# V of the last two chunks moved between the attention's first pairs, chunks taken in turn, and two feed-forward waits moved

## What was changed

Chunks go in the order 0, 4, 1, 5, 2, 6, 3, 7, so that chunks with and without Q alternate. The last two taken (3 and 7) get no V groups in that stage; their transposed activations and V's scales stay in memory, V's weights are loaded again into four ring buffers, and their 8 groups (128 matmuls) become items `vf` in `fill[5]` to `fill[48]`, with ScalarE scaling them out of PSUM. To make room, the attention's small buffers are views of the memory that the first two stages used; Wo's first four pieces are loaded only when the 8 groups are done. In the feed-forward part `res_store` is issued ahead of the next load, and after the first down units `w_diff(Q1)` is made earlier into the other of its two buffers, while `w_diff(Q1 + 1)` moves one unit later.

```diff
@@ feed-forward, SyncE
+                        if kind_f[U - 1] == "d":
+                            res_store(U - 1)
                         if U + 1 in task_at:
                             bg_load(U + 1)
-                        if kind_f[U - 1] == "d":
-                            res_store(U - 1)
@@ feed-forward, VectorE: w_diff
-                        elif U == Q1:
+                        elif U == Q1 + 1:
                             v.wait_ge(s_rs[1], 16 * 8)
...
-                        v.tensor_tensor(sum2[U % 2][:].rearrange("p a b c -> p (a b c)"),
+                        v.tensor_tensor(sum2[(U + (U >= Q1)) % 2][:].rearrange("p a b c -> p (a b c)"),
@@ feed-forward, VectorE: the loop over units
                             w_diag(U)
+                            if U == Q1 + 1:
+                                w_diff(U)
...
                                 w_rows(U + 1)
-                                if U == Q1:
-                                    w_diff(U)
-                                w_diff(U + 1)
+                                if U != Q1:
+                                    w_diff(U + 1)
...
                                 w_rows(U + 1)
+                                w_diff(U + 1)
@@ Q/K/V stage
+        seq = [0, 4, 1, 5, 2, 6, 3, 7]
         for c in range(8):
             base[c] = len(pieces2)
-            pieces2 += list(range(24 if c < 4 else 8))
-            groups += [("k", c, h) for h in range(4)] + [("v", c, t) for t in range(4)]
-            if c < 4:
+            pieces2 += [k for k in range(24 if c % 2 == 0 else 8) if c < 6 or not 4 <= k < 8]
+            groups += [("k", c, h) for h in range(4)]
+            if c < 6:
+                groups += [("v", c, t) for t in range(4)]
+            if c % 2 == 0:
                 groups += [("q", c, h) for h in range(16)]
@@ attention
+    for k in range(64):
+        fill[5 + k * 20 // 64].append(("vf", 0, k))
+        fill[25 + k * 24 // 64].append(("vf", 1, k))
...
+            pp = [XBf[:, 1024 * i:1024 * (i + 1)] for i in range(4)]
...
@@ attention, SyncE
+                    e.wait_ge(s_qs[1], 32)
+                    for k in range(4):
+                        e.dma_start(out=ring[k].rearrange("p a b -> p (a b)"), in_=tern[4 + k]
+                                    ).then_inc(s_vw[k], 16)
...
+                    e.wait_ge(s_vm, 8)
+                    for k in range(4):
                         wo_load(k)
@@ attention, TensorE: beside
+                        elif kind == "vf":
+                            h, dt = k // 16, k % 16
+                            if (c, h) == (0, 0) and dt % 4 == 0:
+                                t.wait_ge(s_vw[dt // 4], 16)
+                            wt = ring[dt // 4].rearrange("p a b -> p (a b)")
+                            mm = t.matmul(pm[b][:], cqT[c][:, dt, h * 128:(h + 1) * 128],
+                                          wt[:, (dt % 4) * 512:(dt % 4 + 1) * 512],
+                                          start=(dt == 0), stop=(dt == NDT - 1))
@@ attention, ScalarE, behind the exponent of pair n
+                        for kind, c, k in fill[n]:
+                            if kind == "vf" and k % 16 == 15:
+                                b, tl = bank_of[("vf", c, k // 16)], v_tile[4 * c + k // 16]
+                                a.wait_ge(s_vm, 4 * c + k // 16 + 1)
+                                a.activation(vaug[:, tl, :, 0:128], ...
```

More of the change, by code:

```diff
@@ L209, in build_program @@
     keep = ExitStack()
[L210 to L214, removed]
+    XBf = sb("keep", [128, 34816], BF16, keep)[:]
+    XB = XBf[:, 0:28672].rearrange("p (a b c) -> p a b c", b=8, c=512)
+    sum1 = XBf[:, 28672:30720].rearrange("p (a b c) -> p a b c", b=8, c=128)
+    sum2a = XBf[:, 30720:32768].rearrange("p (a b c) -> p a b c", b=8, c=128)
+    xqb = XBf[:, 32768:34816]
     kring = [XBf[:, 2048 * i:2048 * (i + 1)].rearrange("p (a b) -> p a b", b=128)
@@ L437, in tail_of @@
                         t.wait_ge(s_i2, quad_no[V])
-                        product(bank(V, "11")[:], sum2[V % 2][:, 1], P5, False, True)
+                        product(bank(V, "11")[:], sum2[(V + (V >= Q1)) % 2][:, 1], P5, False, True)
                         t.wait_ge(s_sd, seed_no[(V, "H")])
-                        product(bank(V, "22")[:], sum2[V % 2][:, 0], P4, False, True)
+                        product(bank(V, "22")[:], sum2[(V + (V >= Q1)) % 2][:, 0], P4, False, True)
                     t.wait_ge(s_const, 16 * 7)
@@ L966, in build_program @@
     vaug = sb("vaug", [128, 32, NKV, VW], BF16, kv_stack, side="right")
+    kxqT1 = sb("k_xqT1", [128, NDT, 512], BF16, keep)[:]
+    stokv = sb("k_stokv", [128, 32], F32, keep)
     def phase_kvq():
         groups, pieces2, base, pend = [], [], {}, []
+        seq = [0, 4, 1, 5, 2, 6, 3, 7]
         for c in range(8):
             base[c] = len(pieces2)
-            pieces2 += list(range(24 if c < 4 else 8))
-            groups += [("k", c, h) for h in range(4)] + [("v", c, t) for t in range(4)]
-            if c < 4:
+            pieces2 += [k for k in range(24 if c % 2 == 0 else 8) if c < 6 or not 4 <= k < 8]
[3 more added lines that the diff above has]
+            if c % 2 == 0:
                 groups += [("q", c, h) for h in range(16)]
@@ L977, in phase_kvq @@
         for c in range(8):
-            pend += [gidx[("k", c, h)] + 1 for h in range(4)] + [gidx[("v", c, 3)] + 1] * 4
-            if c < 4:
+            pend += [gidx[("k", c, h)] + 1 for h in range(4)]
+            if c < 6:
+                pend += [gidx[("v", c, 3)] + 1] * 4
+            if c % 2 == 0:
                 pend += [gidx[("q", c, h)] + 1 for h in range(16)]
@@ L988, in phase_kvq @@
         for c in range(8):
-            for p in ((4, 10, 16, 22) if c < 4 else ()):
+            for p in (() if c % 2 else (4, 10, 16, 22) if c < 6 else (2, 7, 12, 17)):
                 G = gidx[("k", c, 0)] + p
@@ L1008, in phase_kvq @@
             wob = xqb
-            xqT = [kxqT0, sb("k_xqT1", [128, NDT, 512], BF16, st)[:]]
+            xqT = [kxqT0, kxqT1]
             xqt, csr, dg = kxqt, kcsr, kdg
@@ L1014, in phase_kvq @@
             stokf = sb("k_stokf", [128, 32], F32, st)
-            stokv = sb("k_stokv", [128, 32], F32, st)
             ptr = [ps(f"k_ptr{i}", [128, 1024], BF16, st) for i in range(2)]
@@ L1024, in xq_load @@
                             e.wait_ge(s_tr, 2 * (tl - 3))
-                        e.dma_start(out=xqt[tl % 4], in_=xq_scr[tl]).then_inc(s_xq[tl % 4], 16)
+                        e.dma_start(out=xqt[tl % 4], in_=xq_scr[4 * seq[tl // 4] + tl % 4]).then_inc(s_xq[tl % 4], 16)
                     def q_store(c):
                         e.wait_ge(s_ad, rope_no[("q", c, NH - 1)] + 1)
-                        e.dma_start(out=q_scr[4 * c:4 * c + 4].rearrange("b p f -> p b f"),
-                                    in_=qst[c % 2].rearrange("p b h q -> p b (h q)")
-                                    ).then_inc(s_qs[c % 2], 16)
+                        e.dma_start(out=q_scr[2 * c:2 * c + 4].rearrange("b p f -> p b f"),
+                                    in_=qst[c // 2 % 2].rearrange("p b h q -> p b (h q)")
+                                    ).then_inc(s_qs[c // 2 % 2], 16)
                     e.wait_ge(s_bs, 16 * len(tq_no))
@@ L1036, in _ @@
                     for c in range(8):
-                        ng = 24 if c < 4 else 8
+                        ng = (24 if c % 2 == 0 else 8) - (4 if c >= 6 else 0)
                         for k in range(ng):
@@ L1042, in _ @@
                                 e.dma_start(out=ring[n % 6].rearrange("p a b -> p (a b)"),
-                                            in_=tern[k]).then_inc(s_w[n % 6], 16)
+                                            in_=tern[pieces2[n]]).then_inc(s_w[n % 6], 16)
                             if c + 1 < 8:
@@ L1047, in _ @@
                                         xq_load(4 * (c + 1) + j)
-                        if 1 <= c <= 4:
+                        if c % 2:
                             q_store(c - 1)
-                        if c == 5:
+                        if c == 6:
                             e.wait_ge(s_qs[0], 32)
@@ L1053, in _ @@
                                 e.dma_start(out=qb[p], in_=q_scr[order[p]]).then_inc(s_aq[p], 16)
[L1054 to L1059, removed]
                 @block.tensor
@@ L1104, in _ @@
                         else:
-                            n = base[c] + (h if m == "k" else 8 + h)
+                            n = base[c] + (h if m == "k" else (8 if c < 6 else 4) + h)
                             t.wait_ge(s_w[n % 6], 16 * (n // 6 + 1))
@@ L1142, in _ @@
                         pos = G - gidx[("k", c, 0)]
-                        ng = 24 if c < 4 else 8
+                        ng = (24 if c % 2 == 0 else 8) - (4 if c >= 6 else 0)
                         if m == "v":
-                            tl = 4 * c + h
+                            tl = 4 * seq[c] + h
```

(81 more changed lines are left out.)

## The computation

```python
xn = layernorm(x)                              # x: 4 x 4096 x 2048
q, k, v = bitlinear(xn, Wq), bitlinear(xn, Wk), bitlinear(xn, Wv)   # 16 heads, 4 KV heads, d = 128
# bitlinear: weights to {-1,0,1} * scale, activations to 8 bits per row
p = softmax(where(causal, -inf, rope(q) @ rope(k).T / sqrt(128)))
attn = bitlinear(p @ v, Wo)
ffn = ((silu((xn @ gate_w.T) * gate_s) * ((xn @ up_w.T) * up_s)) @ down_w.T) * down_s  # 5632 wide
return x + attn + ffn
```

## The kernel as it stood

| what | profile |
|---|---|
| profiled execution, span of its slowest core | 3025.09 us, 3023.5 us |
| TensorE busy | 2906.8 us (96%) |
| VectorE, ScalarE, GpSimd busy | 1562.7, 1127.0, 442.3 us |
| Q/K/V stage, first to last matmul | 1742.1 to 2223.4 us |
| attention, first 50 pairs | from 2225 us to about 2301 us |
| 2250 to 2300 us: TensorE, VectorE, ScalarE busy | 35.13, 41.16, 26.06 us of 50 |
| granted clock 2250 to 2300, 2265 to 2275 us | 0.82, 0.51 |
| exponent of one pair, ScalarE | 1024 ns |
| V out of PSUM, ScalarE | 687 ns |
| rope on one group, VectorE | 692 + 693 + 683 ns |
| rope's sum for K, GpSimd | 1269 ns |
| store of a chunk's Q, 2048 KB | 13.0 us to landing |
| TensorE's waits in the Q/K/V stage, longest | 1.9 us |

### Its profile

How to read it: one execution, slowest core, us unless ns; L and a number is a source line. 1 busy time by engine, 2 the same in 40 slices (tenths; PEclk the granted TensorE clock), 3 DMA queues, 4 the chain that set the end, 5 groups by cost and what they waited for, 6 DMA issues and landing times. The chain is left out here.

```text
span 3023.5 us, 48453 instructions; the slowest of 8 cores (3010.6 to 3023.5 us)
## 1 busy us (share of the span) xinstructions
PE 2906.8 (96%) x17014; PEld 1484.5 (49%) x17348; DVE 1562.7 (52%) x2232; ACT 1127.0 (37%) x1228; POOL 442.3 (15%) x508
## 2 busy tenths in 40 slices
PE   5999999999999999999999999999988999999997
PEld 3444444444444444444444444444445566666663
DVE  6677665545436666665434355556347434332321
ACT  4222223233122323322222211222346668788870
POOL 0000011000001011010000023333110221111114
PEclk9999999999999999999999999999999999999999
DMA  7888887688878777876899666779721554433338
GB/s 171 168 174 174 179 157 150 146 188 175 189 173 187 164 151 166 182 166 150 181 210 220 158 226 233 264 256 330 251 95 50 147 130 116 106 95 82 82 78 242
DMA packets 138137, 510.97 MB, mean 169 GB/s; under 512 B 15664, under 2 KB 16048, under 8 KB 122544
## 3 DMA queue, kind: packets, MB, share of 16 engines
q0 software_dynamic: 49392, 158.88, 33.9%
q1 hardware_dynamic: 82176, 317.52, 31.8%
q10 hardware_dynamic: 6336, 31.46, 3.1%
HBM read 566.52 MB, written 79.69 MB: 214 GB/s over the span
## 5 line engine op out<-in xcount | busy, mean ns | idle before, releaser
L1460 ACT ACTIVATE a_pp<-a_psc 128x1024 bf16<-128x1024 f32 x544 | 554.7, 1024 | 157.8 <-PE a_psc L1432 133.7
L494 PE MATMUL f_pb<-hdnT,f_raw 128*128 128x512 bf16 x2756 | 607.1, 379 | 3.2
L494 PEld LDWEIGHTS f_pb<-hdnT,f_raw 128*128 128x128 bf16 x2816 | 274.9, 98 | 328.5
L1411 PEld LDWEIGHTS a_pv<-vaug,a_pp 128*128 128x128 bf16 x4352 | 293.2, 99 | 157.8 <-issue 49.1
L1411 PE MATMUL a_pv<-vaug,a_pp 128*128 128x129 bf16 x4352 | 343.9, 222 | 21.7 <-DVE a_pp L1563 11.5
L421 PE MATMUL f_pb<-xnB,f_sum 128*128 128x512 bf16 x1345 | 321.5, 379 | 1.6
L1432 PE MATMUL a_psc<-qw,kT 128*128 128x512 bf16 x974 | 304.5, 385 | 9.9 <-ACT a_pp L1460 2.4
L421 PE MATMUL f_pb<-xnB,f_raw 128*128 128x512 bf16 x1333 | 305.6, 379 | 1.4
L554 ACT ACTIVATE f_arena<-f_pb,c_gs 128x512 bf16<-128x512 f32 x133 | 90.8, 686 | 468.6 <-PE f_pb L421 448.4
L321 POOL DMA_DIRECT2D f_raw<-gu_w x174 | 107.6, 619 | 952.7 <-PE f_pb L421 844.0
L421 PEld LDWEIGHTS f_pb<-xnB,f_sum 128*128 128x128 bf16 x1376 | 134.6, 98 | 162.4
(11 more groups left out here) (135 smaller groups left out, 3162.8 us busy)
## 6 DMA issues: line engine op xcount, KB each, us to landing
f_raw<-gu_w POOLq DMA_DIRECT2D x174, 512.0 KB, 8.8
f_xw<-at_w SPq DMA_DIRECT2D x64, 1024.0 KB, 11.9
xnB<-tern SPq DMA_DIRECT2D x128, 512.0 KB, 8.6
f_xw<-x_perm SPq DMA_DIRECT2D x32, 1024.0 KB, 7.7
f_raw<-dn_w POOLq DMA_DIRECT2D x64, 512.0 KB, 9.7
qw<-tern SPq DMA_DIRECT2D x44, 512.0 KB, 3.9
xq_scr<-f_xqb SPq DMA_DIRECT2D x32, 512.0 KB, 10.3
k_wof<-at_w ACTq DMA_DIRECT2D x16, 1024.0 KB, 10.6
```

What stands on the lines that cost most here:

```text
L494: mm = t.matmul(bank(U, tc)[:], wt[:, it, :], hdnT[:, j * 16 + it, tc * 512:(tc + 1) * 512], start=(j == 0 and it == 0), stop=(j == 2 and ...
L1411: mm = t.matmul(pv[hb][:, o:o + DH + 1], pp[n % 4][:, half * 512 + g * 128: half * 512 + (g + 1) * 128], vaug[:, tile, kv, 0:DH + 1], star ...
L1460: a.activation(pp[n % 4][:], psc[n % 2][:], AF.Exp).then_inc(s_exp, 1)
```

## Expected

TensorE was taken to bound nearly the whole kernel (busy 96%). The sum was 3026.9 - 7.5 - 28 + 2.7 + 10 + 2 = 3006 us; likeliest 3005, eight times in ten between 2994 and 3016 us.

## Timing with the edit

New time over old: 0.9957, so close to no change.

The change makes the kernel faster by 0.43%: 3017.34 us against 3028.49 us (medians of 6 runs each), ratio 0.9957 with a 95% interval of 0.9940 to 0.9974. Some executions of either kernel ran in a slower state, with a lower granted clock on one die; the two medians count them, while the ratio and all times further down leave them out. On the 3026.9 us of before that is 3013.9 us, 13 us less; the forecast was 3005 us, 22 less, with a range of 2994 to 3016 us that holds it.

A forecast was written before the change was run, and what follows sets the result against it.

The forecast's parts named there:

- Eight V groups less in the Q/K/V stage: Q/K/V stage: four V groups took 13.98 us, so moving eight away takes 28 us off.
- The stage ends on a K group: End of the Q/K/V stage: rope and sum replace one evacuation behind the last matmul, adding 2.7 us.
- The attention gives back 10 us: First 50 attention pairs: 28 us of added matmuls would just fit, but waits are uneven; 10 us charged.
- 2 for weights that land late: Attention: weights of V and Wo landing late, charged at 2 us.
- The two feed-forward waits give 7.5 us: Units behind the first down units: earlier store and differences in a free buffer bring back 7.5 of some 8.5 us.
- The alternation of chunks moves little: Q/K/V stage: changed chunk order should move little, as loads hardly held TensorE up; no size given.
- The strongest way to slower: VectorE's chains set the pace, V adds its full 28 us, Q stores delay loads, earlier store gives nothing: about 3042 us.

The follow-up runs named there:

- one further edit: Changed kernel, with VectorE making the next unit's weight sums and differences before the task awaiting the normalized rows' store, second unit behind the down units: 3012.81 us, ratio 0.9929.

## Looking back

### Why the prediction was right in direction and half of its terms, and 9 us too hopeful

The main cause of the measured 13 us is the one forecast: V of two chunks left a stage where TensorE has no gaps and went to one where it has. With V put back in the Q/K/V stage and all else of the change kept, that stage took 475.7 us and the attention 712.0; with V moved, 449.5 and 721.4, and the boundary grew from 1.6 to 5.1 us. Net 13.3 us by these stages, 11.3 us in times on one chip (3024.11 us with V back; 3012.81 us with V moved and one further edit that left the stages as they were).

How much else the change brings depends on the chip. On the one of those two runs the kernel before took 3034.24 us, and all of the change with that further edit took 21.4 us off (ratio 0.9929, 0.9916 to 0.9941), close to the forecast 22; the 10.1 us without V's move are 5.1 of the feed-forward edits and 5.0 of the chunks in turn with the shared memory. Where the kernel before took 3026.61 us, the change took some 16 us off. Why the chips differ, no run shows.

- Eight V groups less in the Q/K/V stage, 28 us: 26.2 us measured. The size was right; a small part went to a new wait of 0.9 to 2.5 us for a transposed tile in the stage.
- The stage ends on a K group, whose rope and sum take longer than V's evacuation, +2.7 us: +3.5 us. VectorE's rope and GpSimd's sum stand behind the last matmul, as said.
- The attention gives back 10 us, and 2 for weights that land late: 9.4 us, 8 of them in the first 50 pairs. The forecast took those pairs for 76 us; they took 84, so there was more room than it thought. Of the 28 us of added matmuls 20 were absorbed. TensorE stood idle for 23.0 us of the 84 before and for 12.9 of the 92 after: that is 10 of them. The other 10 are in the matmuls' own time: TensorE was busy 61.0 us before and 79.1 after, 18.1 us more for work of 28. That goes with the granted clock, 0.86 before and 0.94 after on the slowest core of each, where all these figures are read (0.89 and 0.95 on average over all), but no run held the clock apart. No wait of TensorE for weights shows in these pairs, on any core.
- The two feed-forward waits give 7.5 us: this is the step that failed. With these edits alone the kernel took 3029.12 us against 3034.24 (ratio 0.9984, 0.9974 to 0.9994, too wide to judge it by), but the stretch from the first gate/up unit behind the down units to the Q/K/V stage went from 847.8 to 847.1 us only; in the whole change it lost 1.2 to 2.0 us. The first wait was read rightly, VectorE standing 8.0 us for a store of the down results. What was missed is what stood next in its queue: a background task that waits for the store of the last normalized rows, 7.6 us, with the next unit's sums behind it. The Trainium skill, "PSUM — Partial Sum Buffer", section "Engine vs sequencer instructions", states that the queues of ScalarE, VectorE and GpSimd are strict first in, first out. By that rule, the trace agrees: the task's first operation began at 915.10 us when the store had landed, and only behind its second one, a reduction and a product did the sums start, at 919.89 us. With the sums put ahead of the task they waited 6.7 us for the weights themselves, and the stretch stayed at 846.6 us; but the operation behind the sums, for which TensorE waits, still stood behind the task and began 4.8 us after it. With three background tasks moved 30 to 40 units away TensorE's wait for VectorE went, 27 matmuls in the worst 10 us became 44, and the stretch fell to 842.4 us. That was hardly a matter of traffic: the DMA engines' share stayed at 0.99 (1.03 with the tasks there), and the sums began less than 1 us sooner than with the sums ahead of the task, while the operation behind them began 5.5 us sooner. No run had the whole chain ahead of the task with the task in place, so queue and traffic are not fully held apart. Of the 7.5 us forecast, then, the traces show one or two, and 3.4 more lay behind that second wait.
- The alternation of chunks moves little: on average over the cores it moved 1.7 us (477.4 to 475.7 us in the stage), but it is the slowest core that counts. Without it, one core of each pair waited for loads of weights and activations there and took 479 to 485 us where the other took 474 to 476; with the chunks in turn all took 473.7 to 477.2 us. Timed, the chunks in turn with the shared memory brought 5.0 us beside the feed-forward edits on one chip; as the two ratios (0.9984 and 0.9961) have overlapping intervals, its size is not settled.
- Not forecast: the 85 us behind the last scores, where the output projection runs beside DMA engines that are busy for about 0.9 of the time. They took 93.0 us in the first trace after, 5.3 us more than in the first before, and this looks like lost gain. The same two kernels profiled again gave 89.3 and 90.4. Over eight profiled executions single cores took 85.6 to 99.0 us, in each of them from below 89 to above 90 but in the first one before. Part of that goes with the granted clock: in the first trace after it was 0.93 over the first 75 us on the two longest cores (96.7 and 97.6 us) and 1.00 on the shortest (85.6), though also on one that took 95.2. With V in the attention the means were 93.0, 94.1, 89.3 and 91.5, without it 87.7, 90.4, 89.6 and 88.4 us, a difference of 3.0 us, of which some may belong to the change; that stays open.

The sum with what the runs showed, means of cores and of both traces of each kernel: -1.6 feed-forward, -27.9 Q/K/V stage, +3.5 boundary, +10.3 attention, +2.1 behind it: -13.6 us, where the ratio says -13. The strongest way to slower was that VectorE's chains would make every piece of V cost its full time. It did not come: 28 us of matmuls cost 9.4.

### What to carry to other kernels

Work moved into gaps is absorbed by the gaps and, here for as much again, by a shorter busy time of all matmuls there, beside a higher granted clock; count both, and the boundary that it leaves behind. When a wait is taken from an in-order queue, read what stands behind it and when its inputs land: the second wait here was as long as the first, and putting only the sums ahead of it left the operation that TensorE waits for where it was. Follow the queue up to that operation before another order is given up. And where the slowest of several cores is the time, look at the cores one by one: a wait that shows on half of them can be worth more than its mean.

### What the runs showed of the hardware

- The two cores of a pair differed in the Q/K/V stage, where the longer one waited for loads: 479 to 485 us on one and 474 to 476 us on the other, in both executions of the kernel before and in the one with the feed-forward edits alone.
- The stretch behind the last scores, with the DMA engines busy for about 0.9 of it, varied by 13 us between cores and executions (85.6 to 99.0 us over eight executions of six kernels), while the attention ahead of it stayed within 719.6 to 723.0 us in the four executions with V in it. A difference of 5 us in such a stretch takes more than one trace to believe.
- TensorE stood without work for 5.7 us, from 906.2 to 911.9 us, in the feed-forward part before (core 4). The granted clock was 1.00 up to 910 us, 0.52 over the 5 us in which the gap ended and 0.80 over the 5 after them, that is first almost wholly and then in part at the lower of its two levels, 1.2 GHz:

```profile
905.00:910.00 5.00, 1.16 (x5) 0.36 (x4) 1.35 (x2) 0.00 (x0) 0.00 (x0) 1.00 0.74 290
910.00:915.00 5.00, 3.09 (x8) 1.17 (x9) 4.83 (x7) 0.00 (x0) 1.84 (x3) 0.52 0.41 63
915.00:920.00 5.00, 5.00 (x20) 1.97 (x18) 3.51 (x4) 1.38 (x2) 1.39 (x2) 0.80 1.05 173
```
